# The order of two PSUM evictions on VectorE in each attention quad of a decoder layer

## The edit

In each quad VectorE evicts the pair of heads 2 and 3 first and head 1 behind it; its square of head 1 stays last. No operation is added or taken away, and no wait is changed.

```diff
                         z_second = root[:, q % NBUF, QW:2 * QW]
+                        dve.tensor_scalar(root[:, q % NBUF, 2 * QW:4 * QW],
+                                          PS[:, pair_bank(q):pair_bank(q) + 2, :].rearrange("p j q -> p (j q)"),
+                                          0.0, 1.0, ALU.max, ALU.add).then_inc(sem["z_pair"], 1)
                         if not second_by_scalar(q):
                             dve.tensor_scalar(z_second, PS[:, 1, :], 0.0, 1.0, ALU.max, ALU.add
                                               ).then_inc(sem["z_second"], 1)
-                        dve.tensor_scalar(root[:, q % NBUF, 2 * QW:4 * QW],
-                                          PS[:, pair_bank(q):pair_bank(q) + 2, :].rearrange("p j q -> p (j q)"),
-                                          0.0, 1.0, ALU.max, ALU.add).then_inc(sem["z_pair"], 1)
                         if not second_by_scalar(q):
                             after(dve, "z_second", by_vector(q + 1), b)
                             dve.tensor_tensor(z_second, z_second, z_second, ALU.mult).then_inc(sem["z_sq_second"], 1)
```

## What the kernel has to compute

```python
diff_sq = jnp.maximum(q_norm_sq + k_norm_sq - 2.0 * qk, 0.0)
denom = jnp.maximum((1.0 - c * q_norm_sq) * (1.0 - c * k_norm_sq), 1e-06)
cosh_arg = jnp.maximum(1.0 + 2.0 * c * diff_sq / denom, 1.0)
distance = jnp.arccosh(cosh_arg)
attn = jax.nn.softmax(-distance, axis=-1)
out = jnp.einsum('bhqk,bhkd->bhqd', attn, v)
```

## Baseline

| | |
|---|---|
| time, median of 3 runs | 1467.96 us (1464.7 to 1472.47) |
| profiled execution, its own time | 1469.43 us |
| its span | 1467.6 us |
| mean granted TensorE clock | 0.977 |
| TensorE matmul busy | 1380.3 us, 94% |
| VectorE busy | 1032.4 us, 70% |
| ScalarE busy | 867.7 us, 59% |
| GpSimd busy | 634.3 us, 43% |
| share of the chain that ended last | PE 77%, DVE 8%, issue 5%, ACT 4%, POOL 3% |

### Its profile

One profiled execution on the slowest core, in us unless ns is written; L12 is line 12 of the kernel. 1 busy time (PEld: TensorE's weight loads), 2 busy tenths in 40 slices (PEclk: granted clock), 3 DMA queues, 4 the chain that ended last, 5 costly groups with the idle time before them and its releaser, 6 DMA issues.

```text
span 1467.6 us, 20086 instructions
## 1 busy us (share of the span) xinstructions
PE 1380.3 (94%) x7824; PEld 730.7 (50%) x7824; DVE 1032.4 (70%) x1576; ACT 867.7 (59%) x900; POOL 634.3 (43%) x334
## 2 busy tenths in 40 slices
PE   7798999889999999989999999998999999998979
PEld 5562222268652244368762234367773234357737
DVE  2356999777767878867767878866767787866721
ACT  4436998832348878832338888843337888853310
POOL 1006898610127777810107876820006876821010
PEclk9898999999999999999999999999999999999999
DMA  6730000000030000010030000010030000000020
GB/s 168 250 124 1 2 1 1 2 0 0 5 127 0 1 1 16 1 44 1 0 131 1 1 1 15 1 45 0 1 131 1 1 1 15 1 15 1 1 61 29
DMA packets 38467, 44.12 MB, mean 30 GB/s; under 512 B 5629, under 2 KB 35665, under 8 KB 38353
## 3 DMA queue, kind: packets, MB, share of 16 engines
q1 hardware_dynamic: 38353, 42.60, 9.0%
HBM read 28.31 MB, written 14.29 MB: 29 GB/s over the span
## 4 chain that ended last, share of the span: by engine, by line
PE 77%; DVE 8%; issue 5%; ACT 4%; POOL 3%; DMA 2%; SPq 0%; ACTq 0%; DVEq 0%
PE PS L1263 15%; PE PS L1277 13%; PE PS L1375 8%; PE PS L1232 8%; PE PS L1347 8%; PE PS L1209 8%; PE PS L1152 4%; PE PS L1273 2%; PE PS L1194 2%; PE PS L1359 2%; ACT arena_t L509 2%; PE PS L1290 2%; ACT arena_t L517 1%; PE PS L1181 1%; PE PS L1065 1%
## 5 line engine op out<-in xcount | busy, mean ns | idle before, releaser
L391 POOL TENSOR_TENSOR arena_t<-arena_t 128x1024 f32<-128x1024 f32 x256 | 554.6, 2170 | 323.1 <-DVE arena_t L866 319.6
L517 ACT ACTIVATE arena_t<-arena_t 128x2048 f32<-128x2048 f32 x256 | 487.8, 1909 | 1.2 <-ACT arena_t L509 0.7
L866 DVE TENSOR_SCALAR arena_t<-PS 128x1024 f32<-128x1024 f32 x256 | 311.3, 1216 | 21.9 <-PE PS L1263 21.9
L1263 PE MATMUL PS<-kq 18*128 18x512 f32 x2048 | 295.1, 646 | 25.3 <-ACT arena_t L509 11.7
L509 ACT ACTIVATE arena_t<-PS 128x512 f32<-128x512 f32 (+1 forms) x256 | 180.9, 707 | 152.3 <-PE PS L1263 151.9
L1277 PE MATMUL PS<-arena_t,v_aug 128*32 128x512 f32 x2048 | 256.2, 605 | 2.2 <-ACT arena_t L517 2.2
L864 DVE TENSOR_SCALAR arena_t<-PS 128x512 f32<-128x512 f32 x192 | 131.8, 686 | 104.6 <-PE PS L1263 103.9
L1263 PEld LDWEIGHTS PS<-kq 18*128 18x128 f32 x2048 | 81.5, 184 | 209.6 <-issue 121.0
L1347 PE MATMUL PS<-arena_m,xT 128*128 128x308 f32 x512 | 146.1, 440 | 7.8 <-DVE arena_t L930 7.8
L1375 PE MATMUL PS<-arena_m,arena_a 128*128 128x256 f32 (+1 forms) x640 | 144.4, 381 | 2.3 <-ACT arena_a L576 2.3
L1277 PEld LDWEIGHTS PS<-arena_t,v_aug 128*32 128x32 f32 x2048 | 49.7, 109 | 178.5 <-issue 113.4
(11 more groups left out here) (109 smaller groups left out, 1283.6 us busy)
## 6 DMA issues: line engine op xcount, KB each, us to landing
m_cols_dram<-kq SPq DMA_DIRECT2D x8, 616.0 KB, 7.4
n_rows_dram<-kq SPq DMA_DIRECT2D x16, 308.0 KB
arena_m<-m_cols_dram SPq DMA_DIRECT2D x4, 1232.0 KB, 9.4
arena_m<-n_rows_dram SPq DMA_DIRECT2D x4, 1152.0 KB, 11.8
x<-in_x_dram SPq DMA_DIRECT2D x4, 1024.0 KB, 7.1
arena_w<-in_L_ffn_W_dram SPq DMA_DIRECT2D x4, 1024.0 KB, 8.6
arena_w<-in_L_ffn_W_dram SPq DMA_DIRECT2D x4, 896.0 KB, 4.8
out_dram<-x SPq DMA_DIRECT2D x7, 512.0 KB, 2.8
```

What stands on the lines that cost most here:

```text
L391: pool.tensor_tensor(zt, zt, zt, ALU.mult).then_inc(sem["z_sq_pair"], 1)
L517: act.activation(root[:, q % NBUF, :], root[:, q % NBUF, :], ACT.Sqrt, bias=-1.0).then_inc(sem["rooted"], 1)
L866: dve.tensor_scalar(root[:, q % NBUF, 2 * QW:4 * QW], PS[:, pair_bank(q):pair_bank(q) + 2, :].rearrange("p j q -> p (j q)"), 0.0, 1.0, ALU ...
L1263: mm = pe.matmul(PS[:, bank, :], kT[j * S:j * S + NF, g, kt * P:(kt + 1) * P], qT[j * S:j * S + NF, g, qh * QW:(qh + 1) * QW], start=True, ...
```

## Forecast, written ahead of the run

It took ScalarE as nearly full in batch 0 and TensorE as full in batches 1 to 3; the later release of bank 1 adds 25 and 27 us, 52 in sum, giving 1520 us, range 1498 to 1542.

## Timing with the edit

New time over old: 1.115, so slower.

The changed kernel takes 1638.8 us (median, 1638.36 to 1643.28) against 1470.22 us for the kernel before on the same chips: a ratio of 1.115, 95% interval 1.111 to 1.120. That is 169 us more; 52 us were forecast. The profiled execution has a span of 1636.6 us and a mean granted clock of 0.935 (before 0.977).

A forecast was written before the change was run, and what follows sets the result against it.

The forecast's parts named there:

- Slower, by the release of bank 1: In attention quads, next scores wait for the second head's eviction, now behind the pair's; slower by over 0.5%, chance 0.94.
- The loop: Three quads of four: scores to VectorE 1.24 us, pair 1.13, second head 0.68, to next scores 0.11; 3.16 us.
- The 0.11 us: From the end of an eviction, at 181.39, to the start of the next scores, at 181.50.
- Its size, 52 us: Loss in the attention quads: 25 us in batch 0 plus 27 us in batches 1 to 3, some 3.5%.
- In batch 0 the term: Batch 0 quads go from 2.58 us to a mean of 2.97: 0.39 us more on 64 quads, 25 us.
- In batches 1 to 3 the term: Three quads of four lose 0.23, 0.18 and 0.23 us, the fourth nothing; 9 us a batch, 27 us in three.
- GpSimd gets its pair about 0.6 us earlier, but it has idle time: GpSimd's square of the pair starts earlier; no time counted, as GpSimd is idle in part of most quads.
- VectorE's square now comes straight behind the eviction that it waits for, which adds little while the loop has 0.5 us to spare: VectorE's square of the second head, directly after that head's eviction, adds little; 0.5 us to spare.
- GpSimd's late result does no harm: GpSimd's square of the pair is needed only by the root two quads later; no cost counted.

## Afterwards

### Why the prediction was wrong

The main cause of the measured outcome is a collision that the prediction did not see. VectorE and GpSimd each square scores in SBUF. With the pair of heads 2 and 3 evicted first, GpSimd's square of the pair starts while VectorE still evicts the second head (head 1, in PSUM bank 1), and VectorE's square of that head then cannot get done before GpSimd's ends: it takes 1888 ns instead of 712. That makes 99 of the 169 us by which the kernel became slower (1638.8 against 1470.2 us; 52 us were forecast). The later release of bank 1, which the prediction did name, makes the other 70.

Of the 99 us, 41 lie in batch 0 (241.8 against 200.8 us with GpSimd's square made to start behind VectorE's) and 55 in the other three batches, with little outside them. Most of the 41 comes by way of TensorE's clock, which fell to its lower level while TensorE waited: in 40 quads the lower clock makes some 30 of 37 us, by an estimate from the traces.

- **Slower, by the release of bank 1: right.** The scores of the next quad (four heads by 128 keys by 512 queries) wait for the eviction of the second head, which now comes behind the pair's. The loop was summed to 3.16 us, from 1.24, 1.13, 0.68 and 0.11; with GpSimd's square kept out of the way, the changed order ran at 3.12 us, from 1.20, 1.14, 0.68 and 0.10. The 0.11 us was read off a place where the scores waited for ScalarE's square and not for the eviction, and came out right all the same. With GpSimd's square cut to one column in both orders, the changed one took 1539.7 and the old one 1469.8 us, so this term is 69.9 us.
- **Its size, 52 us: too small by 18.** In batch 0 the term was 25 us and measured 36.7 (200.8 against 164.1, with GpSimd's square made to start behind VectorE's). A mean pitch of 80 / 31 = 2.58 us was compared there with a new pitch worked out from an undisturbed quad. The old mean holds quads of up to 3.99 us, and those long quads remain in the new kernel too, so they belong on both sides. The 40 quads ahead of them took 98.0 us before and 116.6 us with the collision waited away, 2.45 and 2.92 us each: 0.47 us more in a quad and not 0.39, some 30 us in 64. The rest came in the quads in front of and behind these; behind them the clock stood at 0.50 from 265 to 285 us, where it had stayed at 1.00 before. In batches 1 to 3 the term was 27 us and measured 33 (204.1, 207.1 and 204.1 us against 195.1, 193.6 and 193.6). There eight undisturbed quads lost 0.86 us (25.58 against 24.72), some 7 us in a batch where 9 were forecast; the rest was lost in two single quads (3.84 and 3.81 us instead of 2.92 and 2.94) and in spells of the lower clock, at the start of two batches and, with 3 us, near the end of the one of 207.1 us. So two misses partly cancel in that term.
- **"GpSimd gets its pair about 0.6 us earlier, but it has idle time": the step that failed.** The earlier start was put at no cost, as GpSimd's own time was looked at and not what the start meets. It moved from 0.16 us behind VectorE's square to 0.55 us ahead of it, and that cost 99 us.
- **"VectorE's square now comes straight behind the eviction that it waits for, which adds little while the loop has 0.5 us to spare": failed with it.** The spare time was there: VectorE idled 0.57 us in the 3.12 us loop once the collision was waited away. But the square grew by 1.2 us. At the upper clock VectorE then sets the pace: a quad whose second head it squares keeps it for 3.67 us, and four quads of batch 0 take 12.19 us instead of 11.65. Of 226 us more VectorE work some 99 reached the time.
- **GpSimd's late result does no harm: right.** Put behind VectorE's square as well, it cost nothing against cutting it away (1539.0 and 1539.7 us).
- **The clock was not in the sum.** In the changed kernel the granted clock lay at 0.50 to 0.92 in batch 0 between 132 and 212 us. At the lower level TensorE's own products take 4.07 us in a quad and fill it, and four quads take 16.1 us. With the collision waited away it was back at 1.00 from 132 to 252 us, so in that stretch the fall comes with the collision. Its share, some 30 us, is an estimate and was not isolated. Filler products that held the clock up filled TensorE themselves, and the time stayed at 1635.2 us.

Two more runs show the collision with the order of before. A VectorE reciprocal of 1.34 us put between the pair's eviction and the square, so that GpSimd's square starts first, gave 1703.9 us and a square of 1349 ns; the same reciprocal behind the square gave 1569.5 us and 681 ns. So it needs no other release of bank 1, only that GpSimd's square starts first.

The trace of before held the sign: GpSimd's square had a median of 2.27 us and a minimum of 1.89, and showed 2.27 in a quad of batch 1 where it started 0.16 us behind VectorE's square. There the held one was GpSimd, which had time.

The Trainium skill, "SBUF — State Buffer", section "Who interferes with whom", has this rule: a VectorE instruction with two SBUF inputs contends with a GpSimd instruction that reads SBUF, and whichever issues first keeps the shared ports for its whole length. The traces agree on who is held. In the changed kernel 189 of VectorE's 192 squares started behind GpSimd's and ended 0.54 to 0.55 us behind its end; the three that started first took 0.69 us, and GpSimd's then 2.29. The end comes 0.13 us sooner than a whole square of 0.68 us behind GpSimd's end would give. By the same section an instruction with at most one SBUF input, outside the two-port modes, does not contend; the reciprocal's 1.33 to 1.35 us inside GpSimd's instructions and the PSUM evictions' means (1216 and 686 ns before, 1214 and 677 after) agree.

### What to carry to other kernels

Before moving an operation that releases another engine, write down what starts when on both engines afterwards, not only who waits for whom: if VectorE and GpSimd both run two-input operations on SBUF, the order of their starts, here 0.16 us one way or 0.55 us the other, decides which of them is held, and it should be the one with idle time. An operation whose mean exceeds its minimum in the trace (2170 against 1885 ns here) is a hint of such a meeting that is already there. When a pitch is compared with a computed one, both should be of undisturbed quads, or both means. And where TensorE will wait more, look at what a quad costs at its lower clock as well: here four took 12.19 us at the upper level and 16.1 us at the lower.

### What the runs showed of the hardware

- VectorE's square of 128x512 against GpSimd's of 128x1024: 0.68 us when VectorE starts 0.16 us first, and GpSimd's then 2.27 us; 1.89 us when GpSimd starts 0.55 us first, and GpSimd's then 1.89 us. The profile books the hold as busy time of the held engine, with no wait named for it.
- A VectorE reciprocal of 128x192 takes 1.34 us where one of 128x16 takes 0.24 us: (1.34 - 0.24) / 176 is 6.25 ns on average for each further element of a partition, against 0.68 us for a whole two-input square of 128x512.
- In the changed kernel TensorE stood idle for 1.00, 1.51, 0.99 and 1.61 us ahead of the scores at 134.24, 137.89, 143.30 and 147.05 us, and the granted clock fell from 1.00 to 0.50 in the quad of the last. At the lower level it stayed from 172 to 192 us, with TensorE busy for 19.64 of these 20 us and quads of 4.07 us. With the same products in quads of 3.12 us (GpSimd's square behind VectorE's) it was 1.00 from 132 to 252 us.
- A GpSimd square of one column takes 0.19 us alone and 0.57 us when it starts 0.16 us behind VectorE's square of 128x512.
